# Second attention's scores by one matmul of 96 rows per pair of heads, smaller warm-up pieces and a new order of the steps

### What is the reference?

```python
def _L1_xattn_ref(query, key, value, Wq, Wk, Wv, Wo):
    ...
    H, D = (NUM_HEADS, HEAD_DIM)          # 16 heads of 16
    scale = D ** (-0.5)
    q = (query @ Wq.T).reshape(B, L, H, D) * scale
    k = (key @ Wk.T).reshape(B, -1, H, D)
    v = (value @ Wv.T).reshape(B, -1, H, D)
    scores = jax.nn.sigmoid(jnp.einsum('blhd,bshd->bhls', q, k))
    o = jnp.einsum('bhls,bshd->blhd', scores, v).reshape(B, L, E)
    return o @ Wo.T

# x: (2, 1024, 256), ctx: (2, 64, 256)
x = x + L0_xattn(layernorm(x), ctx)       # first attention, 8 heads
x = x + L0_ffn(layernorm(x))              # a linear layer pair for each 256 tokens
x = x + L1_xattn(layernorm(x), ctx, ctx)  # second attention, 16 heads: the change
x = x + L1_ffn(layernorm(x))              # 1024 slots: logits, two softmaxes, slots, gelu, mixing
```

### What does the change do?

The high part of the query is no longer one tile of 128 rows, but four column blocks of one tile `q3`, one for each pair of heads: rows 0 to 31 high, rows 32 to 63 low, rows 64 to 95 high again. ScalarE writes rows 0 to 31 in four copies, VectorE rows 32 to 63 in four subtractions, and a DMA within the core's memory copies rows 0 to 31 to rows 64 to 95. The keys lie as `k3` with high, high, low in the same rows. One matmul of 96 rows then sums the three products of a pair. `slot_s` moves to the place of `se_hi` (so `se` waits until the squares of the slots are made), warm-up steps are 2 matmuls instead of 4 and 11 instead of 8 in number, ScalarE has an Exp ahead of all its steps, and the order of all steps is another.

The order is shown where the start, the second attention and the tail lie; the allocation of `wait_ge` targets that only count in fours is left out.

```diff
@@ -43,47 +43,48 @@
-WARM_UP = 4
+WARM_UP = 2
...
-ORDER = """fold.0.0 rstd.A.0 keys_out warm.0 warm.6 ld_k0 fold.0.1 warm.4 warm.2 rstd.A.1 ld_ctx warm.3 warm.5 keys ld_w.0.0 center
-stats.A.0 aggr.A.0 scores_max.0 values_out scores_out.0 heads_k_out warm.1 fold.0.2 fuse.0.0 ld_q0 softmax_sum.0 warm.7
-ld_w.0.1 softmax_rec.0 heads_k stats.A.1 fold.0.3 softmax_out.0 bias.0 heads_v_out aggr.A.1 rstd.B.0 ld_v0 fuse.0.1 softmax.0
-ld_xT.0 rstd.A.2 csplit.0 scores_max.1 values scores.0 fuse.0.2 scores_out.1 fuse.0.3 attend_out.0 stats.B.0 probsT_out.0
...
+ORDER = """keys_out fold.0.0 ld_ctx warm.0 warm.1 warm.2 ld_k0 warm.3 warm.4 rstd.A.0 warm.5 keys center warm.6 ld_q0 values_out warm.7
+stats.A.0 aggr.A.0 heads_k_out warm.8 fold.0.1 warm.9 ld_v0 scores_max.0 values heads_k scores_out.0 warm.10 ld_w.0.0 heads_v
+softmax_sum.0 softmax_rec.0 softmax_out.0 softmax.0 heads_v_out probsT_out.0 rstd.A.1 stats.A.1 rstd.B.0 scores.0 rstd.A.2
+aggr.A.1 scores_max.1 scores_out.1 fold.0.2 rstd.B.1 attend_out.0 softmax_sum.1 fuse.0.0 softmax_rec.1 fold.0.3 softmax.1
+ld_o0 ld_xT.0 stats.B.0 fuse.0.1 softmax_out.1 probsT.0 aggr.B.0 bias.0 scores.1 probsT_out.1 scores_max.2 normed.B.0 csplit.0
+attend_out.1 attend.0 stats.A.2 scores_out.2 rstd.C.0 fuse.0.2 fuse.0.3 fold.1.0 scores.2 ld_x.0 rstd.B.2 ld_w.0.1 ld_xT.1
...
+softmax_sum.3 softmax.3 ffn_out.1 stats.C.1 query.0 softmax_rec.3 wqo_lo attend.3 aggr.C.1 rstd.C.1 fold.3.0 softmax_out.3
+ld_xT.2 fold.3.2 bias.2 xT_out.B.2 normed.C.1 probsT_out.3 xT.C.1 csplit.2 ld_kv1 query_out.0 ffn.2 xT_out.C.1 ld_w.1.0
+rstd.C.2 ld_x.2 fold.3.3 fold.3.1 fuse.3.0 query.1 ld_w.1.1 ffn_out.2 rstd.B.3 attend_out.3 stats.B.3 sig.0.0 stats.C.2
+aggr.C.2 fuse.3.1 rstd.C.3 normed.C.2 fuse.3.2 sig_out.0.1 sig_out.0.0 xT.C.2 aggr.B.3 query_out.1 sig.0.1 squares.1 squares.0
+se_scale fuse.3.3 sig.1.0 normed.B.3 xT.B.3 val.0.1 sig_out.0.2 bias.3 ld_xT.3 val.0.0 sig_out.0.3 ffn.3 se_out.0 xT_out.C.2
+ld_w.1.3 ld_w.1.2 ld_x.3 csplit.3 xT_out.B.3 val_out.0.1 query.2 proj.0 sig.1.1 ffn_out.3 sig_out.1.1 ld_w.2.0 xT.C.3
+sig_out.1.0 stats.C.3 aggr.C.3 val.1.1 val.1.0 sig.2.0 ld_w.2.2 proj_out.0 query.3 proj.1 ld_w.2.1 normed.C.3 ld_w.2.3
+rstd.D.0 query_out.2 sig.2.1 stats.D.0 xT.D.0 aggr.D.0 sig_out.1.3 sig_out.1.2 xT_out.C.3 val_out.1.1 se_out.2 se_out.1
+sig_out.2.0 sig_out.2.1 normed.D.0 proj_out.1 query_out.3 sig_out.2.2 val.2.0 val.2.1 sig_out.2.3 ld_qo stats.D.1 sig.3.0
+normed_out.D.0 val_out.2.1 aggr.D.1 se_out.3 normed.D.1 proj.2 rstd.D.1 sig.3.1 sig_out.3.1 ld_w.3.3 ld_w.3.0 xT.D.1
+proj_out.2 sig_out.3.0 stats.D.2 xT_out.D.0 normed_out.D.1 aggr.D.2 ld_w.3.1 sig_out.3.2 rstd.D.2 sig_out.3.3 val_out.3.1
+val.3.0 normed.D.2 xT_out.D.1 val.3.1 L_part.0.0 proj_out.3 proj.3 normed_out.D.2 xT.D.2 stats.D.3 aggr.D.3 L_part.1.0
+xT_out.D.2 normed.D.3 xT_out.D.3 ld_w.3.2 L_out.0 rstd.D.3 L_out.1 scale.0 L_part.2.0 L_part.2.1 scale.1 L_out.2 L_part.0.1
...
+hidden_out.0.1 hidden_out.1.1 process.0.0 process.1.0 process.0.1 hidden_out.2.1 process.1.1 res hidden.4.1 hidden.5.0
+hidden.5.1 shift.6 hidden_out.3.1 hidden.6.0 hidden.6.1 hidden.7.0 process.2.1 process.2.0 process.3.0 e2.4 hidden.7.1 fill.1
+e2.5 processedT.0 e2.6 process.3.1 hidden_out.4.0 hidden_out.4.1 res_out hidden_out.5.0 hidden_out.5.1 mix.0.0 shift.7
+hidden_out.6.0 hidden_out.6.1 processedT.1 sums mix.1.0 sums_out hidden_out.7.0 mix.0.1 q3.3 e2.7 mix.1.1 procT_out.0
+hidden_out.7.1 proc_out.0 part.6 procT_out.1 finish proc_out.1 part.7 fill.0
 """
@@ -157,8 +158,8 @@
         sig = [place(f"sig{i}", 2 * GT, 163 + 2 * i) for i in range(4)]
-        q_hi = [place(f"q_hi{i}", KT * GT, kb, F32R) for i, kb in enumerate((191, 171))]
-        q_lo = [place(f"q_lo{i}", KT * GT, kb, F32R) for i, kb in enumerate((193, 173))]
+        q3 = [place(f"q3{i}", 4 * KT * GT, kb, F32R) for i, kb in enumerate((183, 171))]
+        k3 = place("k3", 4 * KT * P, 191, F32R)
         o_hi = place("o_hi", KT * GT, 195, F32R)
@@ -180,12 +181,11 @@
         kc_hi = place("kc_hi", KT * P, 141, F32R)
-        kc_lo = place("kc_lo", KT * P, 142, F32R)
         kc_f = place("kc_f", KT * P, 142)
...
         sq = [place(f"sq{i}", 4 * D, kb) for i, kb in enumerate((179, 121))]
-        slot_s = place("slot_s", SM * D, 183)
+        slot_s = place("slot_s", SM * D, 13)
@@ -238,16 +238,17 @@
         in_x = [sem(f"in_x{i}") for i in range(GROUPS)]
+        in_q3 = [sem(f"in_q3{g}") for g in range(2)]
         in_xT = [sem(f"in_xT{i}") for i in range(GROUPS)]
...
         (consts, hc_ready, k0_psum, v0_psum, kT0_done, vB_done, bo_done, a_psum, a_done, vw_psum, vwf_done,
-         l1_psum, kc_made, kc_hid, kc_lod, vc_made, wqo_hid, wqo_lod) = (sem(n) for n in (
+         l1_psum, kc_made, kc_hid, k3_hid, k3_lod, vc_made, wqo_hid, wqo_lod) = (sem(n) for n in (
              "consts", "hc_ready", "k0_psum", "v0_psum", "kT0_done", "vB_done", "bo_done", "a_psum", "a_done",
              "vw_psum", "vwf_done", "l1_psum", "kc_made", "kc_hi_done",
-             "kc_lo_done", "vc_made", "wqo_hi_done", "wqo_lo_done"))
+             "k3_hi_done", "k3_lo_done", "vc_made", "wqo_hi_done", "wqo_lo_done"))
         slot_sq, slot_rs, gg_ready, se_hid, se_lod = (sem(n) for n in ("slot_sq", "slot_rs", "gg_ready", "se_hi_done", "se_lo_done"))
@@ -350,6 +351,10 @@
+            def again(g):
+                sp.wait_ge(q_hid, 4 * g + 4)
+                sp.dma_start(f(q3[g % 2][2 * PC:3 * PC, :]), f(q3[g % 2][0:PC, :])).then_inc(in_q3[g % 2], 16)
+
             def load_ctx():
@@ -506,6 +511,9 @@
                 copy(kc_hi[:, :], kc_f[:, :], kc_hid)
+                for i in range(4):
+                    for r in range(2):
+                        copy(k3[r * PC:(r + 1) * PC, i * KT * P:(i + 1) * KT * P], kc_f[i * PC:(i + 1) * PC, :], k3_hid)
@@ -526,6 +534,7 @@
                 act.wait_ge(gg_ready, 1)
+                act.wait_ge(slot_sq, 2)
                 act.wait_ge(in_slotT, 16)
@@ -533,7 +542,8 @@
                     act.wait_ge(s_psum, 4 * (g - 1))
-                copy(q_hi[g % 2][:, :], bank[2], q_hid)
+                for i in range(4):
+                    copy(q3[g % 2][0:PC, i * 512:(i + 1) * 512], bank[2][i * PC:(i + 1) * PC, :], q_hid)
@@ -561,8 +571,8 @@
+                act.wait_ge(in_w[g % WBUFS][k], 16 * (g // WBUFS + 1))
                 act.wait_ge(w0_done, 1)
-                act.wait_ge(in_w[g % WBUFS][k], 16 * (g // WBUFS + 1))
                 for c in range(2):
@@ -616,6 +626,8 @@
                      "T_out": weights_T, "S_out": slots, "w1": w1_, "hidden_out": hidden, "e2": e2, "res_out": res, "procT_out": procT_, "proc_out": proc_}
+            act.wait_ge(consts, 1)
+            a_.activation(sc["warm"][:, 3:4], ones[:, 0:1], ACT.Exp).then_inc(warmed, 1)
             for name, *which in STEPS:
@@ -770,7 +782,9 @@
                 dve.wait_ge(kc_hid, 1)
-                low(kc_lo[:, :], kc_f[:, :], kc_hi[:, :], kc_lod)
+                for i in range(4):
+                    rows = slice(i * PC, (i + 1) * PC)
+                    low(k3[2 * PC:3 * PC, i * KT * P:(i + 1) * KT * P], kc_f[rows, :], kc_hi[rows, :], k3_lod)
@@ -796,8 +810,10 @@
             def query(g):
-                dve.wait_ge(q_hid, g + 1)
-                low(q_lo[g % 2][:, :], bank[2], q_hi[g % 2][:, :], q_lod)
+                for i in range(4):
+                    dve.wait_ge(q_hid, 4 * g + i + 1)
+                    cols = slice(i * 512, (i + 1) * 512)
+                    low(q3[g % 2][PC:2 * PC, cols], bank[2][i * PC:(i + 1) * PC, :], q3[g % 2][0:PC, cols], q_lod)
@@ -1052,7 +1068,7 @@
                 else:
-                    pe_.wait_ge(q_lod, g)
+                    pe_.wait_ge(q_lod, 4 * g)
                 for ct in range(KT):
@@ -1065,21 +1081,21 @@
-                pe_.wait_ge(q_lod, g + 1)
+                pe_.wait_ge(q_lod, 4 * g + 2 * half + 2)
+                pe_.wait_ge(in_q3[g % 2], 16 * (g // 2 + 1))
                 if g == 0 and half == 0:
-                    pe_.wait_ge(kc_lod, 1)
+                    pe_.wait_ge(k3_hid, 8)
+                    pe_.wait_ge(k3_lod, 4)
                     pe_.wait_ge(x_ready["B"], GROUPS)
...
                     pe_.wait_ge(s_sig, 4 * g + 2 * half)
-                for ct in range(KT):
-                    for n, (keys, q) in enumerate(((kc_hi, q_lo), (kc_lo, q_hi), (kc_hi, q_hi))):
-                        for i in range(2):
-                            rows = slice(PC * (2 * half + i), PC * (2 * half + i + 1))
-                            last = mm(bank[6 + i][:, ct * GT:(ct + 1) * GT], keys[rows, ct * P:(ct + 1) * P],
-                                      q[g % 2][rows, ct * GT:(ct + 1) * GT], start=n == 0, stop=n == 2, skip_group_check=True)
-                            if ct == KT - 1 and n == 2:
-                                last.then_inc(s_psum, 1)
+                for i in range(2):
+                    j = 2 * half + i
+                    for ct in range(KT):
```

(34 more changed lines are left out.)

### Where does the old version spend its time?

One profiled execution on the slowest core, in us unless ns is written; L12 is line 12 of the kernel. 1 busy time (PEld: TensorE's weight loads), 2 busy tenths in 40 slices (PEclk: granted clock), 3 DMA queues, 4 the chain that ended last, 5 costly groups with the idle time before them and its releaser, 6 DMA issues.

```text
span 195.0 us, 3425 instructions; the slowest of 8 cores (194.3 to 195.0 us)
## 1 busy us (share of the span) xinstructions
PE 188.6 (97%) x1324; PEld 159.7 (82%) x1324; DVE 112.4 (58%) x233; ACT 112.6 (58%) x196; POOL 45.0 (23%) x54
## 2 busy tenths in 40 slices
PE   7999999999979999998999999999999999999995
PEld 7999979999868878767899789889999984785662
DVE  0050698897884487487556696795895940000063
ACT  0064344669758274658515979739847956746600
POOL 1000112141611170312610020000000790900900
PEclk9999999999999999999999999999999999999999
DMA  5999999999910000010050000000000000000001
GB/s 146 257 296 313 339 331 326 348 327 318 289 52 0 0 3 0 0 59 0 0 218 0 0 5 0 0 0 3 0 0 3 0 0 0 0 2 3 0 0 54
DMA packets 5489, 18.01 MB, mean 92 GB/s; under 512 B 609, under 2 KB 1121, under 8 KB 5090
## 3 DMA queue, kind: packets, MB, share of 16 engines
q1 hardware_dynamic: 5474, 17.80, 28.4%
HBM read 17.54 MB, written 0.26 MB: 91 GB/s over the span
## 4 chain that ended last, share of the span: by engine, by line
PE 87%; ACT 5%; DVE 4%; issue 3%; POOL 1%; DVEq 0%; ACTq 0%; POOLq 0%
PE psum L291 13%; PE psum L1021 13%; PE psum L293 13%; PE psum L292 13%; PE psum L922 5%; PE psum L1153 4%; PE psum L1079 4%; PE psum L1251 4%; PE psum L901 3%; PE psum L989 2%; PE psum L1195 2%; PE psum L913 2%; PE psum L1095 2%; PE psum L1010 1%; DVE l_s L816 1%
## 5 line engine op out<-in xcount | busy, mean ns | idle before, releaser
L1021 PE MATMUL psum<-w12r 128*128 128x256 f32 x128 | 30.0, 381 | 0.2 <-DVE c_lo L634 0.2
L1021 PEld LDWEIGHTS psum<-w12r 128*128 128x128 f32 x128 | 23.5, 190 | 3.7 <-issue 0.8
L855 DVE RECIPROCAL rec<-psum 128x512 f32<-128x512 f32 x1 | 3.4, 3357 | 28.5 <-PE psum L1227 28.5
L291 PE MATMUL psum<-e_lo,xn_hi 128*128 128x256 f32 x64 | 18.3, 287 | 0.0
L292 PE MATMUL psum<-e_hi,xn_lo 128*128 128x256 f32 x64 | 18.1, 283 | 0.0
L293 PE MATMUL psum<-e_hi,xn_hi 128*128 128x256 f32 x64 | 18.1, 283 | 0.0
L456 POOL TENSOR_TENSOR part_sum<-part_sum,l_s 128x1024 f32<-128x1024 f32 x6 | 14.3, 2386 | 15.2 <-ACT l_s L600 14.6
L419 POOL TENSOR_SCALAR small<-small 128x2 f32<-128x2 f32 x12 | 3.4, 284 | 53.5 <-DVE small L654 53.5
L569 ACT ACTIVATE w12r<-w12r,w_neg 128x255 f32<-128x255 f32 x32 | 13.8, 496 | 2.9 <-DMA w12r<-in_fw 2.9
L644 DVE BATCH_NORM_STATS2 small<-xs 128x6 f32<-128x256 f32 x32 | 11.9, 413 | 6.4 <-DMA xs<-in_x 6.1
L291 PE MATMUL psum<-xTD_lo,se_hi 128*128 128x256 f32 (+1 forms) x44 | 15.5, 352 | 0.0
(11 more groups left out here) (180 smaller groups left out, 465.7 us busy)
## 6 DMA issues: line engine op xcount, KB each, us to landing
w12r<-in_fw SPq DMA_DIRECT2D x16, 512.0 KB, 16.2
xTA<-in_xT SPq DMA_DIRECT2D x4, 256.0 KB, 15.6
xs<-in_x SPq DMA_DIRECT2D x4, 256.0 KB, 15.7
slot_s<-in_slot SPq DMA_DIRECT2D x1, 1024.0 KB, 21.5
se_f<-in_slotT SPq DMA_DIRECT2D x1, 1024.0 KB, 22.1
w_f<-in_w SPq DMA_DIRECT2D x1, 1024.0 KB, 6.2
wo0s<-in_wo SPq DMA_DIRECT2D x1, 640.0 KB, 15.5
wk0s<-in_wk SPq DMA_DIRECT2D x1, 512.0 KB, 4.6
```

Source lines behind the costliest of these rows:

```text
L291: nc.tensor.matmul(outp, lhs[0], rhs[1], start=start, stop=False, skip_group_check=True)
L1021: last = mm(bank[5][:, m * D:(m + 1) * D], w12r[g % WBUFS][:, w1c + m * P:w1c + (m + 1) * P], w12r[g % WBUFS][:, w2c:w2c + D], start=c == ...
```

### How long did it take before?

| what | value |
|---|---|
| time, median of 3 runs | 196.99 us (196.86 to 197.02) |
| the profiled execution: its own time; span of its slowest core | 198.09 us; 195.0 us |
| PE busy | 188.6 us (97%) |
| PEld (weight load) busy | 159.7 us (82%) |
| DVE busy | 112.4 us (58%) |
| ACT busy | 112.6 us (58%) |
| POOL busy | 45.0 us (23%) |
| granted TensorE clock | full, on all cores |
| DMA, 18.01 MB | 257 to 348 GB/s from 5 to 54 us, nearly nothing after |
| TensorE, score matmuls (L1079) | 96 records of 32 rows x 256 columns, 59.0 to 90.7 us |
| TensorE, warm-up (L922) | 64 records, 10.7 us busy, the first 48 from 0.98 to 9.5 us |

### What happened to the run time?

The kernel now needs 1.0% more time.

The changed kernel took 199.25 us (median of 4 runs) against 196.93 us: 1.0105 of before, 95% interval 1.0073 to 1.0136. It is slower, by about 2.1 to 2.3 us.

What follows compares the result with a forecast made beforehand. The prediction took the tensor engine to bound the kernel where the change acts: 197.0 - 2.0 (scores) - 1.8 (start) + 1.5 (new idle time) = 194.7 us, range 191.8 to 198.2 us.

Steps and rivals of the forecast that it cites:

- The tensor engine bounds the kernel, so the sum is work removed less idle opened: In 57 to 91 us tensor is busy 33.59 of 34 us; new time is old minus tensor work removed plus idle opened.
- Scores save 2 us: Score matmuls: four slots replace six, 0.46 us plus the same 0.2 us against 0.91 us per half; eight halves give about 2 us.
- The start gives 1.8 us: Warm-up: 24 records instead of 48 let the first projection begin near 7.1 us, 2.2 us earlier; 1.8 us counted.
- Narrow pieces take as long as full ones: Query copies and subtractions: if so, about 1.8 us more per group on vector and scalar, 7.2 of 12 us free each.
- They open 1.5 us of idle time, in groups 2 and 3: Query to scores takes 5 us against about 3.5 us of other tensor work in groups 2 and 3; 1.5 us idle added.
- The transfer takes 2.5 us and counts: Third rows' transfer, between query and scores: estimated at 2.5 us from the last stores, within the 5 us chain.
- The strongest other side: vector and scalar fill up, 199 us: In 57 to 91 us the chain stretches 2 us per late group, 6 us in all, giving 199 us; slower: 0.24.

### Why the prediction missed

The main cause of the measured outcome: putting the queries into narrow tiles costs four copies and four subtractions per group, each as long as the full-width one that it replaces (0.61 and 0.69 us). Vector and scalar grew by about 5 us each in 57 to 91 us, the tensor engine waited 6.1 us in place of 0.4 us, for the most part for them, and behind those holes its clock fell to half for some microseconds. With one copy and one subtraction per group (three of four head pairs left out, transfer kept) the kernel took 0.991 of before; with all four and no transfer it took 1.023 on the same chip, and the mean span of its cores was 199.2 us against 193.9 us. The holes filled with useless matmuls gave back about 1.9 us, with the clock. The pieces aren't the only loss on every chip: where the clock also falls by itself in 20 to 60 us, the new order with the old scores and the long first warm-up took 1.013 of before, and with the new scores 1.022.

Step by step:

- *The tensor engine bounds the kernel, so the sum is work removed less idle opened.* Right as far as it goes. It lacked a third term, the pace of what is left: the clock. On the slowest profiled core it was 0.96 over 57 to 100 us, 1.7 us; the core that kept full clock, with more idle time than the slowest (7.4 against 6.4 us), finished at 195.2 us, the slowest at 196.3 us.
- *Scores save 2 us.* Mechanism right, size too small. Four slots instead of six was right, but the 0.2 us around each half, which I kept, mostly went away: 0.48 to 0.57 us against 0.91 us, about 3.1 us in eight halves.
- *The start gives 1.8 us.* The first projection came 2.8 us earlier and, less the longer warm-up behind it, gave 2.3 us on that core. How much of it the slowest core of eight keeps is another matter: with the long first warm-up put back, the mean span rose by 1.3 us and that of the slowest core by 0.3 us.
- *Narrow pieces take as long as full ones.* Right: 2.42 us and 2.84 us for four. The Trainium skill says it ahead of any run: "VectorE: DVE Perf Modes", section "The TRN2 errata — SBUF-src ops pay a fixed extra latency per instruction", gives a cost from PSUM of 120 cycles plus the elements of the free dimension at 0.96 GHz, which is the same for any number of rows. By that, an estimate of 658 ns at 512 columns; the trace has 685 ns at 32 rows and 689 ns at 128.
- *They open 1.5 us of idle time, in groups 2 and 3.* This is the term that failed. It was 5.4 us in 57 to 100 us. I compared one chain (query, copies, transfer, scores: 5 us) with the work between (3.5 us), and called 12 us of free time on each engine slack. Before the scores of groups 2 and 3 the tensor engine did wait 0.74 and 0.71 us, 1.5 us in all. That agreement is partly luck, for my own difference was 1.5 us for each group, and I counted it once. All other waits I had put at nothing, and they are the larger part. The first hole (1.8 us, before the second group's scores) was none of that chain: four copies and eight squares of the slots kept scalar busy from 61.65 to 67.3 us, ahead of the sigmoids that empty the banks. Another (1.2 us, before the products with the values) waited for a sigmoid that stood behind group 3's four copies, and the output's low part (0.7 us) stood behind the four subtractions on vector. A wait of 1.0 us for the layer norm is there with one piece too, so it isn't theirs. With the old scores in the new order 2.5 us of idle time were left in the stretch, where the kernel before had 1.0 us, and with one piece and the transfer 3.4 us. So about 1.5 us of the 5.4 belong to the order and 4 us to the new scores, some 3 us of these to having four pieces and not one.
- *The transfer takes 2.5 us and counts.* It took 2.9 us, and it is what ended the waits of 0.74 and 0.71 us. But without it the kernel gained nothing in this order (1.023 of before), since vector then held up the next steps: the wait for the output's low part grew from 0.7 to 1.5 us. In the old order, where scores follow the query at once, waits of 2.1 to 5.0 us stood in front of each group's scores until the transfer had landed, and the kernel took 1.10 of before.
- *The strongest other side: vector and scalar fill up, 199 us.* In the main that is what happened, and I gave it too little weight and drew the range under it. That its time came out so near is partly luck: it had 6 us of stretched chain in the late groups, where 5.4 us of idle time came, 1.8 us of it in group 1, with 1.7 us of lost clock that it didn't have, and more saved on the scores and at the start.

Not settled: on a chip that lowers the clock by itself, the new order with the old scores ran at 1.013 of before. Most of that goes with a lower mean clock (0.971 against 0.980), but no trace of the kernel before on such a chip shows where. On the chip of the measured result neither the order alone nor the one piece was run, so how the 2.3 us there divide between order and pieces rests on the traces.

### What carries over to other kernels?

Before gathering rows for a taller matmul, count instructions, not elements: a piece of 32 rows costs vector and scalar what 128 rows cost, and it is paid in the stretch where these engines already feed the tensor engine. An engine's free time over a stretch is not slack for a chain; list what else stands in its queue between the new work and the next step that empties or fills a bank. Where a step waits for several things, check the name that the profile gives against the times: two waits put down to a subtraction ended when a transfer landed, and taking the transfer away only showed the next wait behind it. And price idle time on a tensor-bound kernel above its length: behind the holes the matmuls ran at half pace, so 5.4 us of holes cost 7.1 us on the slowest profiled core.

### What did the runs show of the hardware?

- The clock fell to half behind scattered holes, with the tensor engine never idle for more than 1.8 us at once. On the slowest core it was busy 3.20 of 5 us in 75 to 80, 0.84 of 2 in 84 to 86, 1.29 of 2 in 86 to 88 us; then the clock was 0.73 in 88 to 90 and 0.50 in 90 to 92 us, and full again from 94 us. One core of eight, idle a little longer in the same stretch (7.4 us in 57 to 100 us), kept full clock throughout. The Trainium skill, "TensorE: Matmul & The Clock Gate", section "What's actually happening", has these two states, 1.2 and 2.4 GHz, and ties the lower to idleness; the trace agrees in the two levels.
- A short warm-up is a risk where the first weights come late: a core that was busy 1.01 of 3 us in 5 to 8 us was at 0.59 of full clock in 8 to 16 us, its neighbour, busy 2.86 of 3, at full.
- The two chips on which the experiments ran lower the clock of all eight cores to 0.81 in long parts of 20 to 60 us (mean of the cores 0.87 to 0.91 over 20 to 57 us in the experiments' profiles), while the tensor engine, in the new order, has no idle time and the transfers run at 330 GB/s; the kernel before took 199.6 and 200.4 us there, against 196.9 us. The same page, in its warning on the peak-current limiter, states 13/16 (0.8125) of the clock when three or more cores of a die run dense matmuls, held while the load lasts. The level agrees. The duration differs: here the clock was back at full from 60 to 70 us on with the tensor engine as busy, and on the chip of the measured result the clock was full from 20 to 57 us in both kernels.
- The third rows' transfer, 32 rows of 8 KB from and to the core's own memory (a read and a write of 256 KB), landed 2.8 to 2.9 us after its issue.
